# A gated cross-attention and feed-forward block: two roundings move from GpSimd to ScalarE, and two one-element loads move ahead of a weight load

**Trace summary.** The page is one execution under the profiler, slowest core; times in us unless marked ns, Lnnn a source line. Parts: engine busy times, 40 slices in busy tenths (PEclk is TensorE's granted clock), DMA queues, the critical chain, the costliest instruction groups (busy, mean ns, idle before and its releaser), DMA issues.

```text
span 380.0 us, 5775 instructions
## 1 busy us (share of the span) xinstructions
PE 372.0 (98%) x1892; PEld 277.3 (73%) x1903; DVE 233.9 (62%) x499; ACT 215.0 (57%) x346; POOL 214.1 (56%) x156
## 2 busy tenths in 40 slices
PE   6999999999999999999999999999999999999996
PEld 6998877898878898778997778888664444444454
DVE  4774674444762532544113625488899998899785
ACT  3545555325582438696557764586547654654653
POOL 3759899790799964699935790002222442442221
DMA  7955778856587771765675687677123465545432
GB/s 219 365 215 183 271 260 243 275 182 220 165 271 263 237 246 58 224 233 191 223 240 213 208 301 254 210 241 250 20 46 73 81 102 124 95 100 125 94 94 85
DMA packets 44414, 71.23 MB, mean 187 GB/s; under 512 B 27364, under 2 KB 27620, under 8 KB 44132
## 3 DMA queue, kind: packets, MB, share of 16 engines
q1 hardware_dynamic: 42212, 66.99, 57.7%
q10 hardware_dynamic: 2176, 3.90, 2.8%
HBM read 57.38 MB, written 7.34 MB: 170 GB/s over the span
## 4 chain that ended last, share of the span: by engine, by line
PE 84%; POOL 7%; DVE 4%; DMA 2%; ACT 2%; issue 1%; POOLq 0%
PE bank L1322 69%; PE bank L1598 7%; POOL kT_lo L469 2%; POOL v_lo L485 2%; PE bank L1335 2%; PE bank L1358 2%; DMA kraw<-ctxT 2%; PE bank L1440 1%; PE bank L1421 1%; POOL kT_hi L467 1%; DMA xb<-x 1%; POOL v_hi L483 1%; PE bank L1662 1%; DVE wv_lo L964 1%; ACT hid L829 0%
## 5 line engine op out<-in xcount | busy, mean ns | idle before, releaser
L1322 PE MATMUL bank<-ffn_ternary,xqT 128*128 128x512 bf16 (+1 forms) x330 | 68.5, 361 | 0.3
L1322 PEld LDWEIGHTS bank<-ffn_ternary,xqT 128*128 128x128 bf16 x336 | 32.6, 98 | 35.2 <-issue 1.0
L485 POOL TENSOR_TENSOR v_lo<-vraw,v_hi 125x1536 fp32r<-125x1536 f32 x16 | 56.3, 3517 | 1.3
L520 POOL TENSOR_SCALAR hq<-hid 128x768 bf16<-128x768 f32 (+1 forms) x26 | 19.9, 779 | 58.3 <-ACT hid L829 58.3
L469 POOL TENSOR_TENSOR kT_lo<-kraw,kT_hi 128x1500 fp32r<-128x1500 f32 x16 | 50.2, 3136 | 1.3
L823 ACT ACTIVATE hid<-bank,xdq 128x512 f32<-128x512 f32 (+1 forms) x42 | 26.8, 648 | 38.9 <-PE bank L1322 38.4
L467 POOL TENSOR_SCALAR kT_hi<-kraw 128x1500 fp32r<-128x1500 f32 x16 | 23.2, 1449 | 27.5 <-PE bank L1322 26.1
L984 DVE TENSOR_TENSOR v_self_lo<-bank,v_self_hi 128x512 fp32r<-128x512 f32 (+6 forms) x28 | 17.9, 679 | 25.6 <-ACT v_self_hi L593 25.6
L509 POOL TENSOR_SCALAR xc<-xc,xmul 128x512 f32<-128x512 f32 x14 | 9.8, 697 | 40.3 <-DVE xmul L1178 40.3
L1598 PE MATMUL bank<-ffn_ternary_down,hqT 128*128 128x512 bf16 x138 | 32.2, 379 | 0.3
L483 POOL TENSOR_SCALAR v_hi<-vraw 125x1536 fp32r<-125x1536 f32 x16 | 23.8, 1490 | 15.0 <-PE bank L1322 7.7
(11 more groups left out here) (173 smaller groups left out, 926.6 us busy)
## 6 DMA issues: line engine op xcount, KB each, us to landing
ffn_raw<-wffn SPq DMA_DIRECT2D x24, 704.0 KB, 5.0
vraw<-ctx SPq DMA_DIRECT2D x16, 768.0 KB, 4.5
kraw<-ctxT SPq DMA_DIRECT2D x16, 750.0 KB, 5.4
o_dram<-ob ACTq DMA_DIRECT2D x16, 224.0 KB, 4.3
ot<-o_dram SPq DMA_DIRECT2D x14, 256.0 KB, 2.9
x<-x SPq DMA_DIRECT2D x7, 512.0 KB, 5.0
out<-yb SPq DMA_DIRECT2D x13, 256.0 KB, 2.4
xb<-x SPq DMA_DIRECT2D x13, 224.0 KB, 4.8
```

The source lines that it names most:

```text
L485: eng.tensor_tensor(vv[LO][0:CK, u, :, :], vraw[0:CK, :, :], fr(vv[HI][0:CK, u, :, :]), ALU.subtract).then_inc(v_split[u], 1)
L520: eng.tensor_scalar(hq[:, u, a], hid[:, u, a], -MAGIC, 1.0, ALU.add, ALU.mult).then_inc(hq_ok[u], 1)
L1322: ins = nc.tensor.matmul(dst, a, b, start=(n == 0), stop=(n == len(pairs) - 1))
```

**Starting point.**

| What | Value |
|---|---|
| Time, median of 3 runs (lowest to highest) | 381.7 us (381.7 to 382.19) |
| Profiled execution, its own time | 382.01 us |
| Its span in the profile | 380.0 us |
| PE (TensorE) busy | 372.0 us, 98% of the span |
| DVE (VectorE) busy | 233.9 us, 62% |
| ACT (ScalarE) busy | 215.0 us, 57% |
| POOL (GpSimd) busy | 214.1 us, 56% |
| Chain that ended last: PE, POOL, DVE, DMA, ACT | 84%, 7%, 4%, 2%, 2% |

**Reference program.**

```python
# x (16,112,512), ctx (16,375,512), wq/wk/wv/wo (512,512), w1/w3 (1408,512), w2 (512,1408)
h = layernorm(x)
q, k_new, v_new = h @ wq.T, h @ wk.T, h @ wv.T
k, v = concat([ctx, k_new], 1), concat([ctx, v_new], 1)
attn = softmax(q @ k.T / sqrt(512))
x = x + tanh(g_xattn) * ((attn @ v) @ wo.T)
h = layernorm(x)
x = x + tanh(g_ffn) * bitlinear(silu(bitlinear(h, w1)) * bitlinear(h, w3), w2)
```

**Modification.** SyncE issues the two one-element loads of the gates directly after the first load of rows, ahead of the first half of Wq, where before they stood behind the loads of Wk. Two roundings, that of the values of the first sequence (g = 0, u = 0) and that of the keys of the second (g = 0, u = 1), leave GpSimd's program and become copies in ScalarE's, the first one ahead of the copies of projection 4, the second between those of projections 5 and 6. The subtractions stay on GpSimd and wait for the same semaphores as before.

```diff
             load_x(0, 0)
+            eng.dma_start(gin[0:1, 0:1], g_xattn.rearrange("(a b) -> a b", a=1)).then_inc(g_in, 16)
+            eng.dma_start(gin[0:1, 1:2], g_ffn.rearrange("(a b) -> a b", a=1)).then_inc(g_in, 16)
             eng.dma_start(raw(0), wqT[0, :, :, :]).then_inc(pw_in[0], 16)
...
             for n in range(2, 4):
                 eng.dma_start(raw(n), wkT[n - 2, :, :, :]).then_inc(pw_in[n], 16)
-            eng.dma_start(gin[0:1, 0:1], g_xattn.rearrange("(a b) -> a b", a=1)).then_inc(g_in, 16)
-            eng.dma_start(gin[0:1, 1:2], g_ffn.rearrange("(a b) -> a b", a=1)).then_inc(g_in, 16)
             load_k(0, 0)
...
-                eng.tensor_scalar(kT[HI][:, u, :, 0:KC], kraw[:, :, :], 1.0, 0.0, ALU.mult, ALU.add).then_inc(k_hi, 1)
+                if (g, u) != (0, 1):
+                    eng.tensor_scalar(kT[HI][:, u, :, 0:KC], kraw[:, :, :], 1.0, 0.0, ALU.mult, ALU.add).then_inc(k_hi, 1)
...
-                eng.tensor_scalar(vv[HI][0:CK, u, :, :], vraw[0:CK, :, :], 1.0, 0.0, ALU.mult, ALU.add).then_inc(vc_hi, 1)
+                if (g, u) != (0, 0):
+                    eng.tensor_scalar(vv[HI][0:CK, u, :, :], vraw[0:CK, :, :], 1.0, 0.0, ALU.mult, ALU.add).then_inc(vc_hi, 1)
...
             first_q(1, 1)
-            for j in range(4, 7):
-                qk(0, j)
+            act.wait_ge(v_in[0], 16)
+            act.wait_ge(pw_lo, 2)
+            act.wait_ge(wq_lo_pool, 2)
+            nc.scalar.copy(vv[HI][0:CK, 0, :, :], vraw[0:CK, :, :]).then_inc(vc_hi, 1)
+            qk(0, 4)
+            qk(0, 5)
+            act.wait_ge(k_in[1], 16)
+            nc.scalar.copy(kT[HI][:, 1, :, 0:KC], kraw[:, :, :]).then_inc(k_hi, 1)
+            qk(0, 6)
             std_of(2)
             qk(0, 7)
```

**Effect.** With the change the kernel takes 384.32 us, median of 22 runs, against 381.7 us before, median of 22: 2.6 us or 0.7% more. The runs after fall into two groups, 7 between 380.54 and 381.81 us and 15 between 383.87 and 388.63 us, with none between; all 22 runs before lie between 381.17 and 382.7 us. The profiled execution of after is one of the slower group, 386.31 us with a span of 384.3 us.

A forecast was written before the change was run, and what follows sets the result against it. TensorE, busy for 98% of the span, was taken to set the end. Removing its 0.80 us wait gave 381.7 - 0.8 = 380.9 us, range 380.2 to 381.7 us.

The forecast's parts named there:

- 0.80 us wait of TensorE at the fourth sequence's scores: Fourth sequence's scores, start 59.28 us: TensorE's wait for GpSimd's last key remainder should vanish, giving nearly all the gain, 0.80 us.
- two ScalarE copies of about 1.45 us: ScalarE: 1500 or 1536 columns each, put into holes of 1.92 and 1.85 us, expected not to delay the projections.
- The gates' loads delay the first half of Wq by about 0.7 us, which its users can bear: Loads at the start: Wq's first half about 0.7 us later, bearable; later loads come forward by as much.
- a sum of -0.8 us: Whole kernel: 381.7 - 0.8 = 380.9 us, from the vanished wait at the fourth sequence's scores.
- The rival: Wq's second half: 0.7 us delay eats the gain, joined by late ScalarE copy; about 382.2 us; chance of slower 0.08.

**Why the prediction was wrong.**

**The cause.** The kernel became slower because in most runs an instruction of VectorE now loses a race against one of GpSimd, and TensorE waits for it. With the gates' loads ahead of Wq, GpSimd's subtraction for Wk follows the one for Wq after 0.16 us, where it left 0.70 us before. The second of VectorE's two normalisations of the second rows, which ran in that gap, is held up until the subtraction ends: 2.58 us instead of 0.53 us. TensorE waits 1.9 us for it, is then granted 1.2 GHz until about 23.5 us, and begins the key projections 5.1 us late. One added wait that lets the normalisation go first, the rest of the change kept, took the kernel from 384.32 to 381.65 us, with none of ten runs above 383 us, where the change has 15 of 22 and the gates' loads alone, measured beside those ten, have 7 of ten (median 386.49 us).

What in the early gates narrows the gap is shown less closely. They make Wq's first half go out 0.6 us later, at 1.83 instead of 1.22 us; with the gates moved behind that load, still early, the kernel took 380.92 us, with one run of 12 above 383 us. That the delay passes on to Wq's second half, and so to the end of the subtraction for Wq, is argued: that half landed 5.4 to 6.7 us after its issue in the three traces with the gates ahead and 4.8 to 5.9 us in the five without, but in the profiled runs of before and after GpSimd began with it at the same moment, 10.89 and 10.90 us.

**What fits these rows in the notes.** In SBUF — State Buffer, section "Who interferes with whom", the Trainium skill says that VectorE in a two-port mode contends with GpSimd for a shared pair of ports, that whoever issues first has it for the whole instruction, and that the other "fully blocks". The trace agrees: the normalisation that met the 2.35 us subtraction ended 0.27 us behind it, and before the change it took 0.53 us. No row names the mode in which the normalisation ran.

**The roundings: right, their worth only roughly.** The prediction said that the 0.80 us wait of TensorE at the fourth sequence's scores would vanish and that two ScalarE copies of about 1.45 us would fit into holes of 1.92 and 1.85 us. They took 1.49 and 1.46 us and left 0.54 and 0.51 us in the profiled run of the change, 0.15 and 0.51 us in a quick run with the roundings alone. The wait is in no trace of a kernel that has them; with the gates' loads alone it is there, 0.77 us. With the roundings alone the median was 0.26 us below that of before in one comparison and 0.9 us in another (ratios 0.9989 and 0.997); among the runs below 383 us the differences are 0.28 and 0.65 us. So the saving is there, but 0.8 us is at the upper end of what the runs show.

**The step that failed: "The gates' loads delay the first half of Wq by about 0.7 us, which its users can bear".** The delay was 0.6 us and its users could bear it: ScalarE waited 0.61 us for that half, TensorE not at all. What the prediction put at nothing is what the moved loads do to the timing of the engines behind them. It looked at what waits for Wq, and took a normalisation on VectorE that no semaphore ties to GpSimd's subtraction for Wk for independent of it. That cost 1.9 us of waiting and the lower clock behind it, against a sum of -0.8 us. In the six profiled runs without an added wait or a swapped copy, the time from GpSimd's rounding of Wq's second half to ScalarE's first query copy tells the outcome: 1.43 to 1.97 us in the four without a stall, one of which has the gates' loads alone (1.57 us), 1.05 us in the change and 1.07 us in a run with the roundings alone, both with a stall.

**The rival: right place, wrong price.** It named Wq's second half, and expected that a delay of 0.7 us handed on to TensorE, together with a late ScalarE copy, would give 382.2 us. Waits of TensorE for that half exist, 0.4 us in the profiled run of the change and 0.9 us in that with the added wait; the ScalarE copies were not late. What the rival left out is the collision behind it. Among the 15 slower runs the six with a mean clock of 0.999 or 1.000 took 383.87 to 384.41 us, some 2.7 us above the 381.45 us that is the median of the seven quick ones; the nine with a lower mean clock took 384.74 to 388.63 us.

**What stays open.** With the roundings alone and the gates back in their old place, one profiled run lost the same race (3.85 us for the pair, a gap of 0.18 us), and 6 of 23 runs of the kernel before in that comparison took 384.36 us or more, which is taken, not shown, to be the same. Why Wq's second half arrives between 9.9 and 11.4 us in different runs was not tried, and neither was whether the share of lost races belongs to the chip. No slower run that kept the full clock was profiled for the change, so how its 2.7 us come about is not shown.

**What to carry to other kernels.**

A small load at the head of a queue that issues in order delays the issue of the loads behind it, by 0.6 us for two here: put it into a pause in which the queue waits anyway, not ahead of a large load that the first work needs. Where VectorE and GpSimd both work from SBUF, look for pairs that are ordered only by luck; a semaphore that lets the critical one go first cost GpSimd 0.82 us here and took away a stall in which TensorE waited 1.9 us. When a median moves and the runs lie in two groups, look for a race and read the trace of a run from each group.

**What the runs showed of the hardware.**

- A gap of 0.16 to 0.18 us between two GpSimd subtractions was too short for the second of two VectorE normalisations, in both traces that have it: it took 2.58 and 2.61 us. With 0.54 to 0.70 us it took 0.53 us, in three traces. A gap of 0.93 us was of no use where that normalisation was not ready before the second subtraction began.
- A pause of TensorE of 1.90 us, in a stretch in which it was busy for 0.60 of 2.50 us, was followed by a granted clock of 1.2 GHz from about 16.7 to 23.5 us, although it was busy throughout those. A pause of 1.1 us, in the kernel with the earlier copy of Wk, was not: its mean clock is 1.000.
- Two loads of four bytes, issued ahead of a 512 KB load, left the DMA engines at 189 to 230 GB/s from 3 to 4 us, where they moved 359 to 371 GB/s without, and the loads of the second rows landed 4.2 to 4.7 us after their issue instead of 2.8 to 3.0 us.
